# Audio tower on eight cores: keys turned once, values slotted by transfers, block-diagonal biases, denser score rows, and three products of ones at the start

## What was changed

The biases of Q, K and V lie as columns in one tile, are turned by one product, and are spread into a block-diagonal tile on VectorE. The feed-forward bias takes the same way and enters the bank by a product ahead of each feed-forward tile. The spread of rows reads all 128 partitions (the rest zero), for two rows; the third (`bo`) is loaded by a broadcast transfer. Rotated keys of all groups are turned in one product and masked per group as they are written back. The values are brought to their slots by transfers. Scores lie 23 columns apart. Three products of ones instead of one open TensorE's queue. The order of the calls is changed in all queues. Cut to its core:

```diff
-WARM_UPS = 1
+WARM_UPS = 3
...
+PIECES = [[(s, max(TILES[j][0] - at - s * SEQ, 0), j, max(at + s * SEQ - TILES[j][0], 0),
+            min(at + (s + 1) * SEQ, sum(TILES[j])) - max(at + s * SEQ, TILES[j][0]))
+           for s in range(CHUNK) for j in CHUNK_TILES[c] if max(at + s * SEQ, TILES[j][0]) < min(at + (s + 1) * SEQ, sum(TILES[j]))]
+          for c, at in enumerate(CHUNK_AT)]
...
+            def load_output_bias():
+                sp.dma_start(bo_all, rows_in[2 * HID:3 * HID].partition_broadcast(P)).then_inc(bo_here, 16)
+            def slot_values(c):
+                sp.wait_ge(v_out, max(CHUNK_TILES[c]) + 1)
+                sp.wait_ge(slots_zero, 1)
+                for s, at, j, row, n in PIECES[c]:
+                    sp.dma_start(v_slots[s * Q + at:s * Q + at + n, c, :], v_rows[row:row + n, j, :]).then_inc(v_here[c], 16)
...
-            def spread_qkv_bias():
+            def turn_qkv_bias():
                 pe.wait_ge(ident_set, 1)
                 pe.wait_ge(bias_lo_s, 1)
-                for n in range(BLOCKS):
-                    at = n % (BLOCKS // 2) * P
-                    mm = nc.tensor.matmul(wide[:, n // (BLOCKS // 2), at:at + P], bias_columns[:, n, :], ident, start=True, stop=True)
-                mm.then_inc(bias_spread, 1)
+                nc.tensor.matmul(turn_bank[:, 0:P], qkv_columns, ident, start=True, stop=True).then_inc(bias_spread, 1)
...
-                bank = (wide[:, 2, :], wide[:, 3, :], turn_bank[:])[r]
-                nc.tensor.matmul(bank, ident[0:len(ROWS), r:r + 1].broadcast_to([len(ROWS), P]), rows_raw, start=True, stop=True).then_inc(rows_spread, 1)
+                bank = wide[:, 2 + r, :]
+                nc.tensor.matmul(bank, ident[:, r:r + 1].broadcast_to([P, P]), rows_raw, start=True, stop=True).then_inc(rows_spread, 1)
...
-                for g in range(GROUPS):
-                    mm = nc.tensor.transpose(k_bank[j][:, g * P:g * P + m], k_pad[0:m, g * P:(g + 1) * P], ident[0:m, 0:m])
-                mm.then_inc(k_turned, 1)
+                nc.tensor.transpose(k_bank[j][:, 0:m], k_rows[0:m, :], ident[0:m, 0:m]).then_inc(k_turned, 1)
...
-            def v_slot(c):
-                pe.wait_ge(picks_set, len(PICKS))
-                pe.wait_ge(v_out, max(CHUNK_TILES[c]) + 1)
...
+                pe.wait_ge(v_here[c], 16 * len(PIECES[c]))
...
+                bank = bank[0:m, 0:cols.stop - cols.start]
+                pe.wait_ge(f_bias_ready, 1)
+                nc.tensor.matmul(bank, bias_on[:, 0:m], f_bias[:].rearrange("p n q -> p (n q)")[:, cols], start=True, stop=False)
...
-            def spread_f_bias():
+            def turn_f_bias():
                 pe.wait_ge(ident_set, 1)
-                pe.wait_ge(f_col_s, 1)
+                pe.wait_ge(f_col_lo_s, 1)
                 pe.wait_ge(angles_out, 1)
-                for k in range(KH):
-                    mm = nc.tensor.matmul(turn_bank[:, k * P:(k + 1) * P], f_col[:, k:k + 1].broadcast_to([P, P]), ident, start=True, stop=True)
-                mm.then_inc(f_bias_acc, 1)
+                nc.tensor.matmul(turn_bank[:, 0:P], f_columns, ident, start=True, stop=True).then_inc(f_bias_acc, 1)
...
+            def diagonal_rows(t, turned_bias, own, n):
+                shape = [P, n, P]
+                return nc.vector.tensor_tensor(t[:], turned_bias.unsqueeze(1).broadcast_to(shape), own[:].unsqueeze(2).broadcast_to(shape), ALU.mult)
+            def qkv_bias_rows():
+                dve.wait_ge(own_blocks_s, 2)
+                dve.wait_ge(bias_spread, 1)
+                diagonal_rows(bias_r, turn_bank[:, 0:P], own_block, BLOCKS).then_inc(bias_out, 1)
...
-                nc.vector.tensor_copy(kT[:, :, t:t + m], k_bank[j].rearrange("p (g t) -> p g t", g=GROUPS)[:, :, 0:m]).then_inc(kT_s, 1)
+                dve.wait_ge(in_group_s, GROUPS)
+                shape = [P, GROUPS, m]
+                nc.vector.tensor_tensor(kT[:, :, t:t + m], k_bank[j][:, 0:m].unsqueeze(1).broadcast_to(shape),
+                                        in_group[:].unsqueeze(2).broadcast_to(shape), ALU.mult).then_inc(kT_s, 1)
```

The head of TensorE's queue, before and after:

```diff
             warm_up()
-            spread_row(0)
-            spread_row(1)
             x_turn(0, 0)
             x_turn(0, 1)
-            spread_row(2)
-            spread_qkv_bias()
-            fold_turn(0)
+            turn_qkv_bias()
+            spread_row(0)
+            spread_row(1)
             x_product(0, 0)
             x_turn(1, 0)
+            x_turn(1, 1)
             x_product(0, 1)
+            fold_turn(0)
             x_product(0, 2)
-            x_turn(1, 1)
+            x_turn(2, 0)
+            x_turn(2, 1)
             x_product(0, 3)
+            x_product(1, 0)
+            x_product(1, 1)
             x_product(0, 4)
```

More of the change, by code:

```diff
@@ L200, in audio_tower @@
             "part_acc", "part_cos", "part_sin", "roped_k", "roped_q", "v_out"))
-        (k_turned, q_turned, kT_s, qT_s, v_slotted, v_slots_s) = map(sem, (
-            "k_turned", "q_turned", "kT_s", "qT_s", "v_slotted", "v_slots_s"))
+        (k_turned, q_turned, kT_s, qT_s, in_group_zero, in_group_s) = map(sem, (
+            "k_turned", "q_turned", "kT_s", "qT_s", "in_group_zero", "in_group_s"))
+        v_here = [sem(f"v_here{c}") for c in range(CHUNKS)]
         (s_acc, s_max, s_shifted, p_exp, p_sum, p_inv, p_scaled, p_turned) = map(sem, (
@@ L332, in _ @@
             load_unit(1)
+            load_unit(2)
             load_wo()
-            load_unit(2)
             load_unit(3)
             load_unit(4)
+            load_output_bias()
+            slot_values(0)
+            slot_values(1)
             load_unit(5)
             load_unit(6)
+            slot_values(2)
+            slot_values(3)
             load_unit(7)
@@ L466, in project @@
                 cols = slice(i * PART, (i + 1) * PART)
-                nc.tensor.matmul(bank, bias_on[:, 0:m], bias_r[:, i, :], start=True, stop=False)
+                nc.tensor.matmul(bank, bias_on[:, 0:m], bias_r[:].rearrange("p n q -> p (n q)")[:, cols], start=True, stop=False)
                 for k in range(KH):
@@ L680, in _ @@
             unit_product(5)
+            wo_tile(0)
             values(2)
-            wo_tile(0)
+            unit_product(6)
             values(3)
@@ L991, in constants @@
             def constants():
                 nc.gpsimd.memset(ones[:], 1.0).then_inc(ones_set, 1)
-                nc.gpsimd.memset(ident_wide[:], 0.0).then_inc(ident_zero, 1)
+                nc.gpsimd.memset(rows_raw, 0.0).then_inc(rows_zero, 1)
+                nc.gpsimd.memset(ident, 0.0).then_inc(ident_zero, 1)
+                pool.wait_ge(ident_zero, 1)
+                nc.gpsimd.affine_select(out=ident, in_=ident, compare_op=ALU.not_equal, fill=1.0, base=0,
+                                        pattern=[[-1, P]], channel_multiplier=1).then_inc(ident_set, 1)
@@ L1008, in clear, with clear_slots @@
                 nc.gpsimd.memset(qT[:, :, TOK:], 0.0)
                 nc.gpsimd.memset(prob[:, :, :, SEQ:], 0.0).then_inc(pads_zero, 1)
-            def pick_matrices():
-                pool.wait_ge(ident_set, 1)
-                for i, (c, j) in enumerate(PICKS):
-                    at = IDENT_AT + CHUNK_AT[c] - TILES[j][0]
-                    for s in range(CHUNK):
-                        ins = nc.gpsimd.tensor_copy(picks[:, i, quadrant(s)], ident_wide[:, at + s * SEQ:at + s * SEQ + Q])
-                    ins.then_inc(picks_set, 1)
+            def clear_slots():
+                nc.gpsimd.memset(v_slots[:], 0.0).then_inc(slots_zero, 1)
@@ L1055, in _ @@
             constants()
+            clear_b()
+            clear_slots()
+            clear_pads()
             fold_roots(0)
@@ L1084, in _ @@
             divide(3)
+            add_output_bias(0)
+            add_output_bias(1)
+            add_output_bias(2)
             inverse_root("f", 0)
@@ L1176, in bias_low, with f_bias_low, own_blocks, f_bias_rows @@
                 dve.wait_ge(bias_hi_s, 1)
-                nc.vector.tensor_tensor(bias_columns[:, :, Q], qkv_bias[:], bias_columns[:, :, 0], ALU.subtract).then_inc(bias_lo_s, 1)
+                nc.vector.tensor_tensor(qkv_columns[:, BLOCKS:2 * BLOCKS], qkv_bias[:], qkv_columns[:, 0:BLOCKS], ALU.subtract).then_inc(bias_lo_s, 1)
+            def f_bias_low():
+                dve.wait_ge(f_col_hi_s, 1)
+                nc.vector.tensor_tensor(f_columns[:, KH:2 * KH], f_col[:], f_columns[:, 0:KH], ALU.subtract).then_inc(f_col_lo_s, 1)
+            def own_blocks():
+                dve.wait_ge(ident_set, 1)
+                for t, n in ((own_block, BLOCKS), (f_own_block, KH)):
+                    nc.vector.tensor_tensor(t[:], ident[:, 0:n], ident[:, n:2 * n], ALU.add).then_inc(own_blocks_s, 1)
+            def diagonal_rows(t, turned_bias, own, n):
[5 more added lines that the diff above has]
+                diagonal_rows(bias_r, turn_bank[:, 0:P], own_block, BLOCKS).then_inc(bias_out, 1)
+            def f_bias_rows():
```

(93 more changed lines are left out.)

314 lines of the change are left out of this document (128 added, 186 removed).

## The computation

```python
h = layer_norm(x, g1, b1) @ W + b; h = layer_norm(h, g2, b2)       # 1024 -> 512
n = layernorm(h); Q = rope(n @ Wq + bq); K = rope(n @ Wk + bk); V = n @ Wv + bv   # 16 heads in 4 groups of 32
h = h + softmax(causal(Q K^T / sqrt(32))) V @ Wo + bo
weight = ((sigmoid(pweight) - sigmoid(nweight)) . (exps * sigmoid(mask))) * scale  # four bits per weight
h = h + layernorm(h) @ weight^T + quantised(pbias - nbias) * biasscale
```

## The kernel as it stood

| | |
|---|---|
| time, median of 3 runs | 102.72 us (102.3 to 103.2) |
| profiled execution | 101.79 us, its span on the slowest core 100.0 us |
| spans of the 8 cores | 97.6 to 100.0 us |
| TensorE busy | 88.6 us (89%) |
| VectorE busy | 74.4 us (74%), 93% from 10 to 50 us |
| ScalarE busy | 52.1 us (52%) |
| GpSimd busy | 43.5 us (44%) |
| transfers | 15.58 MB |
| chain that ended last | TensorE 30% of the span, issue 3%, GpSimd 2%, VectorE 1%; it begins at 61.4 us |
| one product with 512 columns of the first matrix | 394 to 433 ns mean, the starts 230 ns apart |

### Profiler output for the unedited kernel

How to read it: one execution, slowest core, us unless ns; L and a number is a source line. 1 busy time by engine, 2 the same in 40 slices (tenths; PEclk the granted TensorE clock), 3 DMA queues, 4 the chain that set the end, 5 groups by cost and what they waited for, 6 DMA issues and landing times. The chain is left out here.

```text
span 100.0 us, 2110 instructions; the slowest of 8 cores (97.6 to 100.0 us)
## 1 busy us (share of the span) xinstructions
PE 88.6 (89%) x743; PEld 64.6 (65%) x743; DVE 74.4 (74%) x153; ACT 52.1 (52%) x86; POOL 43.5 (44%) x87
## 2 busy tenths in 40 slices
PE   6999999749999995989984799969997999999990
PEld 1334886337678883976973689736554678677880
DVE  0135799999988999999998298987995568933621
ACT  1307959145783283942635794529755934763000
POOL 7400528999971276075727022295032020179000
DMA  3959998799973000199999992000968000000152
GB/s 35 300 152 315 332 313 214 159 247 278 244 233 115 20 0 0 48 255 222 295 329 313 234 336 74 7 0 20 358 164 310 3 0 0 0 0 7 42 184 76
DMA packets 13158, 15.58 MB, mean 156 GB/s; under 512 B 1014, under 2 KB 10998, under 8 KB 13148
## 3 DMA queue, kind: packets, MB, share of 16 engines
q1 hardware_dynamic: 12854, 15.42, 52.8%
q10 hardware_dynamic: 294, 0.03, 0.3%
HBM read 14.70 MB, written 0.75 MB: 154 GB/s over the span
## 5 line engine op out<-in xcount | busy, mean ns | idle before, releaser
L350 PE MATMUL s_bank<-weights,acts 128*128 128x512 f32 (+1 forms) x24 | 10.4, 433 | 2.1 <-DVE weights L1160 2.0
L971 POOL TENSOR_TENSOR q_stage<-row_stage,with_sin 128x256 f32<-128x256 f32 (+1 forms) x6 | 6.3, 1055 | 9.4 <-DVE with_sin L1262 9.4
L352 PE MATMUL s_bank<-weights,acts 128*128 128x512 f32 (+1 forms) x24 | 9.5, 394 | 0.0
L351 PE MATMUL s_bank<-weights,acts 128*128 128x512 f32 (+1 forms) x24 | 9.4, 394 | 0.0
L350 PE MATMUL wide<-weights,acts 128*128 128x512 f32 (+2 forms) x24 | 9.0, 374 | 0.0
L352 PE MATMUL wide<-weights,acts 128*128 128x512 f32 (+2 forms) x24 | 8.6, 357 | 0.0
L351 PE MATMUL wide<-weights,acts 128*128 128x512 f32 (+2 forms) x24 | 8.6, 357 | 0.0
L351 PE MATMUL wide<-wqkv_lo,hT_hi 128*128 128x384 f32 (+1 forms) x24 | 8.1, 337 | 0.0
L352 PE MATMUL wide<-wqkv_hi,hT_lo 128*128 128x384 f32 (+1 forms) x24 | 8.1, 337 | 0.0
L350 PE MATMUL wide<-wqkv_hi,hT_hi 128*128 128x384 f32 (+1 forms) x24 | 8.1, 336 | 0.0
L350 PEld LDWEIGHTS s_bank<-weights,acts 128*128 128x128 f32 (+1 forms) x24 | 4.5, 187 | 4.3 <-issue 3.3
(11 more groups left out here) (183 smaller groups left out, 252.5 us busy)
## 6 DMA issues: line engine op xcount, KB each, us to landing
unit_stage<-in_ffn_units SPq DMA_DIRECT2D x2, 1024.0 KB, 13.1
q_stage<-in_ffn_units SPq DMA_DIRECT2D x2, 1024.0 KB, 15.0
row_stage<-in_ffn_units SPq DMA_DIRECT2D x2, 1024.0 KB, 8.6
w_stage<-in_ffn_units SPq DMA_DIRECT2D x2, 1024.0 KB, 10.3
w_stage<-in_W SPq DMA_DIRECT2D x3, 512.0 KB, 10.3
w_stage<-in_Wqkv SPq DMA_DIRECT2D x3, 512.0 KB, 5.3
row_stage<-in_x_rows SPq DMA_DIRECT2D x2, 512.0 KB, 10.7
w_stage<-in_Wo SPq DMA_DIRECT2D x4, 256.0 KB, 4.9
```

The lines of the kernel that those rows point to most:

```text
L350: nc.tensor.matmul(bank, lh, rh, start=first, stop=False)
L351: nc.tensor.matmul(bank, lh, rl, start=False, stop=False)
L352: return nc.tensor.matmul(bank, ll, rh, start=False, stop=last)
L971: nc.gpsimd.tensor_tensor(q_rows[0:m, dst], with_cos[0:m, src], with_sin[0:m, src], ALU.add).then_inc(roped_q, 1)
```

## Expected

The prediction took TensorE's queue, busy for 89% of the span, to set the end. Gains 2.5 + 2.2 + 1.3 + 1.0, less 1.0 added work and 1.0 turned into waits, made 5.0 us: 97.7 us, range 95.0 to 101.0.

## Measured

New time over old: 0.917, so faster.

The changed kernel takes 94.59 us (median of 4 runs, 93.9 to 95.66) against 102.51 us before on the same chip, about 7.9 us less. Times in this text are medians of all runs, but ratios and their 95% intervals leave out executions in the chip's slower state (here two of the four, with 93.9 and 94.3 us left). The ratio is 0.917, interval 0.908 to 0.927.

A forecast was written before the change was run, and what follows sets the result against it.

The forecast's parts named there:

- the net of the waits: TensorE's waits in the middle: 1 us gained from two long waits, 1.0 us lost again to work turning into waits.
- the two longest waits: TensorE's waits of 2.0 and 1.9 us, from VectorE's chain; the new order should take about half, say 1 us.
- for work that only turns into waits: Deduction of 1.0 us from the sum, for work taken off that would not shorten the time.
- TensorE's work removed from there to the second tile's output product: Middle: slotting products go, 2.2 us, and nine of twelve key turns, 1.3 us.
- added work at the tail: Four bias products of at most 0.4 us ahead of the feed-forward tiles, costing about 1 us.
- twelve slotting products: Middle, TensorE: products that bring values to their slots, 0.18 us each; removing them was to gain 2.2 us.
- nine turns of keys: Middle, TensorE: nine of twelve key turns, 0.15 us each; removing them was to gain 1.3 us.
- The start: Preamble: one row spread (2.07 us) goes, twelve bias products become two (about 2.5 us); 2.5 us gained after losses.
- TensorE's clock: Preamble: products of three rows leave the clock low; three products of ones over 128 rows should raise it by first turns.
- The block-diagonal biases: Extra work of some 1.5 us on VectorE, which can lie in the stretch from 10 to 50 us.
- The way to end slower: VectorE sets the pace until 60 us; evacuations and value transfers behind unit loads hold TensorE up: 104.5 us, chance 0.06.

## Afterwards

### Why the prediction was right in direction and too small

**The main cause is the order of the calls, and the prediction gave it 1 us.** All functions of the changed kernel, called in the order of the kernel before, took 105.69 us, which is 3.5 us slower than the kernel before on that chip (102.23 us); in the new order they take 94.59 us. So the order is worth 11.1 us to the same functions, and without it the new functions bring nothing. By the traces of the two, 8.3 us of that is idle time of TensorE (18.3 against 10.0 us), and 3.3 us is the same instructions taking longer (TensorE busy for 85.4 against 82.1 us) at a lower granted clock, 0.93 to 0.97 in the mean of a core against 0.98 to 1.00; the clock was lower in every run of the old order, and why is open. With the new order only ahead of the first projection the kernel took 100.88 us (4.8 us gained), and the rest of the new order gave the other 6.3 us; but the rest alone, behind the old head, took 107.84 us and gained nothing, so the two shares are not independent. Two things were not tried: the new order with all the old functions, and other placings of the new calls in the old order. One badly placed call had cost 14 us there, so a better old order may exist, and 11.1 us is the worth of this order against that one.

**The step that failed** is the net of the waits. The prediction gave 1 us for the two longest waits ("the new order should take about half") and took 1 us off again "for work that only turns into waits", so nothing in sum. By stretches of the two traced executions (100.0 and 92.1 us), its terms were:

| | forecast | measured |
|---|---|---|
| ahead of the first projection | 2.5 | 3.1 |
| TensorE's work removed from there to the second tile's output product | 3.5 | 3.7 |
| waits | 1.0 - 1.0 | 2.3 |
| added work at the tail | -1.0 | -1.2 |
| sum | 5.0 | 7.9 |

In the third row TensorE's idle time between the first projection and the second tile's output product fell from 4.4 to 2.1 us; with the new functions in the old order it rose to 7.3 us. (The longer of the two waits of the prediction, 2.0 us and now 0.5 us, lies in the first row.) In that stretch the decisive wait is not among the two that the prediction looked at. Nine small transfers of the values take 7 us to issue on SyncE's queue. The old order let them start at 68.64 us, and TensorE idled 2.9 us ahead of a product with the values; the new order lets them start at 60.2 us, 1.6 us after the unit product that they follow began, with the output product of a tile between them and their first use, and 0.7 us of the wait is left. Reading TensorE's two longest waits said nothing of the order of the other four queues.

**The work taken off TensorE: right in size, but its worth hangs on the order.** The prediction counted 2.2 us for twelve slotting products and 1.3 us for nine turns of keys. The transfers in place of these products, alone, in the kernel before, brought nothing (103.78 against 102.23 us): TensorE waited 0.97 us for rotated queries right behind one of the products, which had filled part of that wait, and the transfers made a new wait of 2.1 us. In the new order they bring 3.3 us (97.92 us with the products put back), since the products also wait for copies, and others for theirs, 2.1 us in three waits. The keys were not measured alone; in the two traces their turns take 1.8 and 0.9 us. That the sum came out near for this row needed the new order, which the prediction did not ask for.

**The start: the size was nearly right, the mechanism not, so luck has a part in it.** Forecast was 2.5 us; the first projection came 3.1 us earlier. The prediction put it on TensorE's clock, held down by products over three rows, and on TensorE's own work. What set the first product was VectorE's queue: an operation of 0.16 us, which every first product needs, stood behind a copy that waits for GpSimd and takes 1.2 us. It ran at 13.10 us in the kernel before, at 15.21 us with all the shortened work in the old order (first product at 15.53 us), and runs at 8.42 us now (first product at 9.82 us). Three products of ones in the old kernel put the spreads and turns at the 2.4 GHz level and did not move its time (102.85 against 102.81 us). The changed kernel with one took 95.44 us, which its interval does not tell apart from 94.59 us, with the first product at 9.06 to 11.53 us on the eight cores against 9.76 to 11.87 us. The part on the clock itself fits: in the kernel before TensorE worked without a gap from 0.98 to 13.45 us, 5.9 us of it over three rows, and stayed slow to the end of that stretch, while with three products of ones ahead of the same work it was fast by 5.9 us. The Trainium skill (TensorE: Matmul & The Clock Gate, Part 1: The HAM clock gate) says of the low clock at the start that "the ramp penalty is <1% of a typical kernel span"; in these runs the medians are 0.9% apart, which their intervals do not tell from nothing, so the runs agree.

**The added work was right.** The four bias products lie at the tail: from the second tile's output product to the end it is 20.4 us against 20.2 us before, though a unit product of 1.0 us left that stretch, so they and what comes with them cost 1.2 us; the forecast was 1 us. The block-diagonal biases take VectorE 1.6 us in two operations; the forecast was 1.5 us.

**The way to end slower** named in the prediction, value transfers queued behind the loads of units, is what the new functions in the old order showed: 2.9 us of idle time ahead of one product with the values, and 105.69 us in all, against the 104.5 us named. The new order avoided most of it; 0.7 us is left.

### What to carry to other kernels

When the busiest engine waits in a stage, what is taken off it there may be worth nothing until the order changes; look for the wait beside the work before the work is priced. Look in every queue for a short operation that many wait for and that stands behind a long wait of its own, and in the queue that issues transfers for small ones behind a load that waits. When a change brings new parts and a new order, run the new parts in the old order: it is one kernel, and it tells whether the new parts carry the result alone. Compare busy times of the same instructions as well as waits: here 3.3 us of the difference was clock, and some of VectorE's operations took three times as long beside GpSimd's.

### What the runs showed of the hardware

- Issuing transfers can fill a queue: in the changed kernel SyncE's queue took 0.56 to 1.75 us for each of 18 slot transfers of at most 11.5 KB (median 0.77 us), and 7.0 us for the last nine in a row, where a load of 1 MB took 0.37 to 0.57 us. Size alone does not set it: in the kernel before, one load of 1 MB took 5.53 us to issue (48.08 us). What does is not shown. The Trainium skill (DMA: Bandwidth & Descriptors, Issuing engines are not separate DMA queues) says that the sequencer's time to initiate a DMA "is usually small relative to the DMA itself". For a single transfer the trace agrees: the last of the nine took 0.56 us to issue and landed 4.58 us after its issue began (66.66 us). Nine in a row add up to more than that.
- The granted clock does not tell all: in the kernel before it reads 1.00 from 0 to 13.45 us, while the turns of `x` take 1.01 us instead of 0.55 and the bias products 0.24 us each where products of the same shape take 0.18 us later, so TensorE was at its 1.2 GHz level. The durations show it.
- The granted clock fell to 0.50 at full load in stretches like 15 to 18 us of the changed kernel (turns of `x` then 1.05 us instead of 0.60), at different times on different cores. Mean clocks of the cores in the traced runs were 0.98 to 1.00 in the changed kernel and 0.93 to 0.97 in the old order, so such stretches are part of that difference.
- Operations of VectorE took longer beside certain ones of GpSimd: the rotated keys of a tile of 128 rows took 0.28 to 0.32 us in the changed kernel and 0.82 to 0.87 us in the old order, with the same layout, where each ran beside an operation of GpSimd on 256 columns. In the kernel before, with padded rows, they took 0.81 to 0.87 us, beside GpSimd too, so the padding is not shown to cost anything. A copy of six columns took 1.12 to 1.23 us while GpSimd worked on 512 columns, and 0.15 to 0.22 us elsewhere.
